# Zero-point sums of a quantised feed-forward layer: four 32-column matmuls side by side in place of full-width ones in sequence

## The diff under test

The sums are computed as four matmuls of 32 columns each, written to partitions 0, 32, 64 and 96. Strips 0, 2 and 3 take the high part of the input and strip 1 the low part, each with its own accumulation, where before both parts were added up in every copy. The sums are then stored over all 128 partitions (high parts in strips 0, 1 and 3, the low part of strip 2), and the table of scale times zero point has four copies (high, high, high, low). The matmul counts are 8 x 4 for 8 x 2 in the group sums and 28 x 4 for 28 x 2 in the hidden sums; the zero-point matmuls take 128 rows of the array where they took 72 or 92.

```diff
-COPIES = (0, 32, 64)
-GU_ROWS, DOWN_ROWS = COPIES[2] + GROUPS, COPIES[2] + IT
+STRIP = 32
+STRIP_PARTS, STRIP_SZ, HALF_STRIP = (0, 1, 0, 0), (0, 0, 0, 1), 2
+ROWS = STRIP * len(STRIP_PARTS)
...
-    for at in COPIES:
-        c16[:, C_ONES + IT - 1 + at] = -1.0
+    c16[:, C_ONES + IT - 1] = -1.0
...
-        def minus_ones(g, rows):
+        def minus_ones(g):
             at = C_ONES + IT - 1 - g
-            return c16[:, at:at + rows]
+            return c16[:, at:at + STRIP]
...
-                for copy, a in enumerate((0, 0, 1)):
+                for strip, a in enumerate(STRIP_SZ):
                     for name, to, rows in (("sz_gu", sz, GROUPS), ("sz_down", szd, IT)):
-                        sp.dma_start(to[COPIES[copy]:COPIES[copy] + rows, :], d[name][a]).then_inc(sz_copied, 16)
+                        sp.dma_start(to[STRIP * strip:STRIP * strip + rows, :], d[name][a]).then_inc(sz_copied, 16)
...
-                copy(sums_hi[0:rows, :], bank[SUM_BANK][0:rows, 0:T]).then_inc(sums_hi_done, 1)
-                copy(sums[0:rows, :], bank[SUM_BANK][0:rows, 0:T]).then_inc(sums_hi_set, 1)
+                copy(sums_hi[0:ROWS, :], bank[SUM_BANK][0:ROWS, 0:T]).then_inc(sums_hi_done, 1)
+                copy(sums[0:ROWS, :], bank[SUM_BANK][0:ROWS, 0:T]).then_inc(sums_hi_set, 1)
...
                 for g in range(GROUPS):
-                    for a in range(2):
-                        last = nc.tensor.matmul(bank[SUM_BANK][0:GU_ROWS, 0:T], minus_ones(g, GU_ROWS), x1s[a][:, g, :],
-                                                start=(g == 0 and a == 0), stop=(g == GROUPS - 1 and a == 1), skip_group_check=True)
+                    for strip, a in enumerate(STRIP_PARTS):
+                        last = nc.tensor.matmul(bank[SUM_BANK][STRIP * strip:STRIP * (strip + 1), 0:T], minus_ones(g), x1s[a][:, g, :],
+                                                start=(g == 0), stop=(g == GROUPS - 1), skip_group_check=True)
...
-                    last = nc.tensor.matmul(halves[chain(i)][:, half, :], sz[0:GU_ROWS, half * INNER + i * P:half * INNER + (i + 1) * P],
-                                            sums[0:GU_ROWS, :], start=False, stop=True, skip_group_check=True)
+                    last = nc.tensor.matmul(halves[chain(i)][:, half, :], sz[0:ROWS, half * INNER + i * P:half * INNER + (i + 1) * P],
+                                            sums[0:ROWS, :], start=False, stop=True, skip_group_check=True)
...
                 pe.wait_ge(h_lo, i + 1)
-                for a in range(2):
-                    last = nc.tensor.matmul(bank[SUM_BANK][0:DOWN_ROWS, 0:T], minus_ones(i, DOWN_ROWS), hs[a][i % 2],
-                                            start=(i == 0 and a == 0), stop=(i == IT - 1 and a == 1), skip_group_check=True)
+                for strip, a in enumerate(STRIP_PARTS):
+                    last = nc.tensor.matmul(bank[SUM_BANK][STRIP * strip:STRIP * (strip + 1), 0:T], minus_ones(i), hs[a][i % 2],
+                                            start=(i == 0), stop=(i == IT - 1), skip_group_check=True)
...
-                    nc.tensor.matmul(to[:, :], sums[0:DOWN_ROWS, t * P:(t + 1) * P], szd[0:DOWN_ROWS, h * 512:(h + 1) * 512],
+                    nc.tensor.matmul(to[:, :], sums[0:ROWS, t * P:(t + 1) * P], szd[0:ROWS, h * 512:(h + 1) * 512],
                                      start=False, stop=True, skip_group_check=True).then_inc(final_done, 1)
```

More of the change, by code:

```diff
@@ L73 @@
 C_IDENT, C_CAUSAL_Q, C_CAUSAL_K, C_SAME, C_DIAG, C_ONES = np.cumsum([0, P, 2 * P, SLOT, P, SLOT]).tolist()
-C16 = C_ONES + DOWN_ROWS + IT - 1
+C16 = C_ONES + STRIP + IT - 1
 def host_constants(half):
@@ L552, in low_wo @@
                 nc.gpsimd.tensor_tensor(wo[1][:, kt, :], wo_stage[kt % WO_RING], wo[0][:, kt, :], ALU.subtract).then_inc(wo_lo_pool, 1)
-            nc.gpsimd.memset(sz[0:GU_ROWS, :].bitcast(F32), 0.0).then_inc(sz_zeroed, 1)
-            nc.gpsimd.memset(szd[0:DOWN_ROWS, :].bitcast(F32), 0.0).then_inc(sz_zeroed, 1)
+            nc.gpsimd.memset(sz[0:ROWS, :].bitcast(F32), 0.0).then_inc(sz_zeroed, 1)
+            nc.gpsimd.memset(szd[0:ROWS, :].bitcast(F32), 0.0).then_inc(sz_zeroed, 1)
             nc.gpsimd.memset(power[:, :], -0.5).then_inc(pool_set, 1)
@@ L734, in _, with high_sums @@
                          scale=X1_SCALE).then_inc(x1_hi, 1)
-            def high_sums(n, rows):
+            def high_sums(n):
                 act.wait_ge(sums_done, n + 1)
-                copy(sums_hi[0:rows, :], bank[SUM_BANK][0:rows, 0:T]).then_inc(sums_hi_done, 1)
-                copy(sums[0:rows, :], bank[SUM_BANK][0:rows, 0:T]).then_inc(sums_hi_set, 1)
+                copy(sums_hi[0:ROWS, :], bank[SUM_BANK][0:ROWS, 0:T]).then_inc(sums_hi_done, 1)
+                copy(sums[0:ROWS, :], bank[SUM_BANK][0:ROWS, 0:T]).then_inc(sums_hi_set, 1)
             act.wait_ge(ratios_set, 1)
@@ L765, in _ @@
                 else:
-                    high_sums(0, GU_ROWS)
+                    high_sums(0)
             for pair in (1, 2):
@@ L773, in _ @@
                 if pair == 1:
-                    high_sums(1, DOWN_ROWS)
+                    high_sums(1)
             for h in range(2):
@@ L982, in zero_points @@
                     pe.wait_ge(sums_set, 1)
-                    pe.wait_ge(sz_copied, 96)
+                    pe.wait_ge(sz_copied, 16 * 2 * len(STRIP_SZ))
                 taken(("link", i, GROUPS - 1), LINK_BY[GROUPS - 1])
                 for half in range(2):
-                    last = nc.tensor.matmul(halves[chain(i)][:, half, :], sz[0:GU_ROWS, half * INNER + i * P:half * INNER + (i + 1) * P],
-                                            sums[0:GU_ROWS, :], start=False, stop=True, skip_group_check=True)
+                    last = nc.tensor.matmul(halves[chain(i)][:, half, :], sz[0:ROWS, half * INNER + i * P:half * INNER + (i + 1) * P],
+                                            sums[0:ROWS, :], start=False, stop=True, skip_group_check=True)
                 last.then_inc(bank_full, 1)
@@ L1288, in _, with low_sums @@
                     low_x1(t, h)
-            def low_sums(n, rows):
-                lo = slice(COPIES[1], COPIES[1] + rows)
+            def low_sums(n):
+                lo = slice(STRIP * HALF_STRIP, STRIP * (HALF_STRIP + 1))
                 dve.wait_ge(sums_hi_set, n + 1)
@@ L1315, in _ @@
                 else:
-                    low_sums(0, GROUPS)
+                    low_sums(0)
             for pair in (0, 3):
@@ L1321, in _ @@
                 if pair == 0:
-                    low_sums(1, IT)
+                    low_sums(1)
             def add_output(h):
```

## The computation

```python
def dequantize(imatrix, scales, zeros, group_size, out_dtype):   # group_size 128
    rs = jnp.repeat(scales, group_size, axis=0)
    rz = jnp.repeat(zeros, group_size, axis=0)
    return ((imatrix.astype(rs.dtype) - rz.astype(rs.dtype)) * rs).astype(out_dtype)
...
gate = jax.nn.silu(jnp.dot(x, gate_proj))       # x (4, 512, 1024), gate_proj (1024, 3584)
up = jnp.dot(x, up_proj)
return jnp.dot(gate * up, down_proj)            # down_proj (3584, 1024)
```

## Baseline

| | before |
|---|---|
| time, median of 2 (lowest to highest) | 358.94 us (358.46 to 359.41) |
| the profiled execution's time / its span | 358.59 us / 356.6 us |
| spans of the 8 cores | 352.8 to 356.6 us |
| mean granted clock | 0.948 to 0.954 |
| TensorE (PE) busy | 317.0 us, 89%, 2980 matmuls |
| VectorE (DVE) busy | 264.4 us, 74% |
| ScalarE (ACT) busy | 199.7 us, 56% |
| GpSimd (POOL) busy | 94.3 us, 26% |

### One profiled run, no edit

The page is one execution under the profiler, slowest core; times in us unless marked ns, Lnnn a source line. Parts: engine busy times, 40 slices in busy tenths (PEclk is TensorE's granted clock), DMA queues, the critical chain, the costliest instruction groups (busy, mean ns, idle before and its releaser), DMA issues.

```text
span 356.6 us, 7498 instructions; the slowest of 8 cores (352.8 to 356.6 us)
## 1 busy us (share of the span) xinstructions
PE 317.0 (89%) x2980; PEld 245.4 (69%) x2980; DVE 264.4 (74%) x569; ACT 199.7 (56%) x472; POOL 94.3 (26%) x135
## 2 busy tenths in 40 slices
PE   3965978999999999995788999999999999999980
PEld 1433855776776655543557888889888898888670
DVE  2769277766889977937256888888888888888855
ACT  4654332253558676213277676776767677676540
POOL 4005621253435333107002122221212122121223
PEclk9995996999999999996599999999999999999997
DMA  7999545024455835950999999999777910000003
GB/s 189 267 264 292 127 141 122 2 52 158 144 112 76 251 128 96 162 99 3 171 164 162 168 171 174 176 171 186 136 136 139 159 21 1 2 3 0 2 0 118
DMA packets 17536, 44.08 MB, mean 124 GB/s; under 512 B 2258, under 2 KB 10194, under 8 KB 15654
## 3 DMA queue, kind: packets, MB, share of 16 engines
q0 software_dynamic: 2016, 22.02, 36.0%
q1 hardware_dynamic: 15486, 21.59, 22.0%
HBM read 62.66 MB, written 2.97 MB: 184 GB/s over the span
## 4 chain that ended last, share of the span: by engine, by line
PE 64%; DMA 15%; DVE 7%; ACT 4%; SPq 3%; issue 3%; POOL 2%; POOLq 0%; ACTq 0%
PE bank L1003 27%; PE bank L1014 13%; PE bank L786 8%; DMA q_turned<-rope_stage 3%; DMA k_turned<-rope_stage 3%; PE bank L883 3%; DMA w_in<-woT 2%; DMA q_stack<-q_turned 2%; DMA x_space<-xT 2%; DMA w_in<-w_second 2%; PE bank L864 2%; PE bank L837 2%; PE bank L1022 2%; SPq L438 2%; PE bank L986 2%
## 5 line engine op out<-in xcount | busy, mean ns | idle before, releaser
L1296 DVE TENSOR_TENSOR bank<-bank,scales_in_sbuf 128x512 f32<-128x512 f32 x193 | 124.1, 693 | 24.0 <-PE bank L1003 22.2
L748 ACT ACTIVATE bank<-bank,scales_in_sbuf 128x256 f32<-128x256 f32 x278 | 106.8, 450 | 34.8 <-PE bank L1003 34.8
L1003 PE MATMUL bank<-q_stack,x_space 128*128 128x256 f16 x384 | 51.4, 273 | 0.1
L606 POOL CAST rope_stage<-k_stack 128x256 f16<-128x256 f32 x28 | 11.1, 395 | 135.9 <-DVE k_stack L1301 135.9
L709 ACT ACTIVATE x_space<-bank 128x448 f32<-128x448 f32 (+1 forms) x48 | 24.8, 526 | 34.4 <-PE bank L869 18.8
L1003 PEld LDWEIGHTS bank<-q_stack,x_space 128*128 128x128 f16 x384 | 37.1, 98 | 5.6 <-DVE bank L1296 1.1
L1003 PE MATMUL bank<-q_stack,wq_space 128*128 128x256 f16 x256 | 34.8, 272 | 0.0
L786 PE MATMUL bank<-x_space,wq_space 128*128 128x256 f16 x192 | 30.0, 289 | 5.0 <-DVE wq_space L1080 5.0
L1121 DVE TENSOR_REDUCE chunk_max<-bank 128x32 f32<-128x512 f32 x32 | 21.8, 687 | 11.2 <-PE bank L839 11.1
L1003 PEld LDWEIGHTS bank<-q_stack,wq_space 128*128 128x128 f16 x256 | 25.0, 98 | 3.0
L1014 PE MATMUL bank<-rope_stage,x_space 128*128 128x256 f16 x192 | 26.5, 273 | 0.0
(11 more groups left out here) (122 smaller groups left out, 571.8 us busy)
## 6 DMA issues: line engine op xcount, KB each, us to landing
x_space<-w POOLq DMA_DIRECT2D x6, 1536.0 KB, 22.5
wq_space<-w POOLq DMA_DIRECT2D x4, 1536.0 KB, 15.1
w_in<-woT SPq DMA_DIRECT2D x8, 512.0 KB, 6.9
slot_space<-w POOLq DMA_DIRECT2D x2, 1536.0 KB, 17.0
kv_space<-w POOLq DMA_DIRECT2D x2, 1536.0 KB, 15.7
w_in<-w_late SPq DMA_DIRECT2D x8, 320.0 KB, 5.6
x_space<-xT SPq DMA_DIRECT2D x8, 256.0 KB, 6.1
w_in<-w_second SPq DMA_DIRECT2D x8, 256.0 KB, 6.6
```

The source lines that it names most:

```text
L606: nc.gpsimd.tensor_copy(hs[0][i % 2], hidden[i % 2]).then_inc(h_hi, 1)
L748: last = nc.scalar.activation(part, part, ACT.Copy, scale=by[:, half:half + 1])
L1003: last = nc.tensor.matmul(halves[chain(i)][:, half, :], weights(i)[:, half * HID + g * P:half * HID + (g + 1) * P], x1s[a][:, g, :], start ...
L1296: nc.vector.tensor_tensor(halves[b], halves[b], over_tokens(by), ALU.mult).then_inc(dve_took, 1)
```

## Timing with the edit

Slower: a run takes 1.1% more time than it did.

The change made the kernel slower: ratio of its times to those of before 1.0106, 95% interval 1.0080 to 1.0132, which is +3.8 us on 358.85 us. The medians of all executions are 363.3 us (32 runs) against 358.85 us (31 runs). Both contain executions in which one die ran at a lower clock, and the ratio leaves these out.

A forecast was written before the change was run, and what follows sets the result against it. The prediction took TensorE to bound the feed-forward half. From 358.9 us it took 1.1 us for the hidden sums and 1.1 us for the group sums, giving 356.7 us, with a range of 354.4 to 359.2 us.

The forecast's parts named there:

- The wider copies and the two extra small loads add nothing on the path.: Outside the sums: the wider copies and two added loads were put at no time on the path.
- 40 ns saved per tile: Feed-forward hidden sums: 40 of 107 ns saved in each of 28 tiles, 1.1 us, bounds 0 and 3 us.
- four run together: Hidden sums: four narrow matmuls run at once, costing one place of 107 ns where two places took about 215.
- a stagger of 20 to 39 ns between the strips: Hidden sums: strips start 20 to 39 ns apart, so the last of four ends 60 to 117 ns behind the first.
- its own 9.7 us: Attention values: 64 narrow f32 instructions would need about 9.7 us in sequence, against 2.48 us seen.
- 1.6 us gained, 1.1 kept: Group sums: eight foursomes take 1.7 us in place of 3.4, gaining 1.6 us with stagger; 1.1 us counted after give-back.
- 0.4 us off for links at half clock: Links after the group sums: they then run at half clock, giving back 4 x 107 = 0.4 us.
- The strongest other side: Both sums: foursomes run one behind another, 6.0 us and 3.4 us more, 368 us; slower by over 2% had chance 0.04.

## Looking back

### Why the prediction was wrong

The prediction was 356.7 us, in a range of 354.4 to 359.2, and the kernel became slower by 3.8 us (ratio 1.0106, 1.0080 to 1.0132). "Wide" is a matmul of 72 to 128 columns here, "narrow" one of 32, and a foursome four narrow ones side by side.

**Main cause.** The change adds two loads, the fourth copy of the zero-point tables, to the DMA queue of the SP engine in the middle of attention. They hold up the landing of a store behind them, from 5.5 to 8.1 us after its issue (median of the cores), and with it the last loads of wo, the weights of attention's output projection. ScalarE waits for those in order, and TensorE stalls at 122 to 127 us in five cores where one did before. With the loads kept and every sum full-width again, the kernel was 1.0078 times the time of before (+2.8 us). With these two loads moved behind the wo loads that kernel was at 0.9957, and the whole change with the same move at 0.9999 (0.9930 to 1.0069). The rest of the 3.8 us is the feed-forward part: +2.5 us at the hidden sums and -1.4 us at the group sums. 2.5 - 1.4 + 2.7 = 3.8, where 2.7 is the remainder and 2.8 what the loads measured alone. The moves gained more than this, about 3.8 us in the whole change and 4.3 us with full-width sums (differences of ratios, good to some 2 to 3 us); that surplus is not explained.

The forecast was a gain of 2.2 us, so it missed by 6.0 us: 3.6 at the hidden sums (1.1 gained was forecast, 2.5 lost was measured), 2.7 at the loads (nothing was forecast), less 0.3 at the group sums.

**"The wider copies and the two extra small loads add nothing on the path."** This step failed: a term of 2.7 us was put at nothing, with no reason beyond "small". What counts is what stands behind the loads in the queue. The loads for the zero points issue up to 105 us, and the store of q_turned follows at 106; 9.0 us went by on core 7 until it had landed, against 5.1 before. The packets show it: each load into 8 rows goes as 8 packets of 14,336 bytes, mostly of about 1.8 us, and half of the store's 256 packets start only when the last of these has ended. One more such load means 8 more of them. Of the wider tables nothing is seen: with 128 rows in every zero-point matmul the tiles kept their 151.5 us.

**Hidden sums: 40 ns saved per tile, 1.1 us, "with bounds of 0 and 3 us".** This step failed too, and in its sign: +2.5 us, which is outside its bounds. The mechanism "four run together" was right, the four start within some 10 ns. The prediction feared a stagger of 20 to 39 ns between the strips, from attention's 64 narrow instructions in 2.48 us, 39 ns each, and there was none. By its own 9.7 us for them in sequence, four at a time take 2.4 us, or 38 ns each, so the 39 ns were the pace of four side by side and no sign of a stagger. In its place it missed the price of changing from wide to narrow matmuls and back. The foursome starts 0.20 us behind the last wide one, and the next wide one 0.22 us behind the foursome, so one foursome costs 0.42 - 0.107 = 0.315 us in the stream, against 0.215 for two wide ones. In attention 72 narrow instructions stand in one piece and share one way in and one way out. The way in could be read there before the change, on core 0 at full clock, 0.20 us from the last wide start to the first narrow one:

```profile
70.06 0.27 PE L839 MATMUL bank<-c16s 128*128 128x256 f16 x1
70.26 0.45 PE L849 MATMUL bank<-c16s,bias 128*32 128x128 f16 x5
```

With eight narrow matmuls in one place 27 tiles took 2.7 us more, 0.10 us for each added four. With the same four split over two places they took 9.2 us more, or 8.0 without the 1.2 us of the last tile, 0.30 us for each added place. So the price lies in the switch and not in the instruction. The Trainium skill, page "TensorEngine Tiling (Array Packing)", section "Tiling Modes", says that changing the tiling mode, unlike changing the tile, drains the engine. The traces agree, with about 0.21 us beyond the stream for in and out together at full clock.

**Group sums: 1.6 us gained, 1.1 kept.** The direction was right and the size somewhat low: the piece shrank from 3.41 to 1.83 us, and 1.4 us remained at the first hidden sum (start of the group sums to it 15.05 us against 16.5). The forecast took 0.4 us off for links at half clock and then counted 1.1, where 1.6 - 0.4 is 1.2; the links did run at half clock (granted clock 0.50), and 0.1 to 0.2 us was lost.

**The strongest other side**, foursomes one behind another for 368 us, did not happen. It named the wrong way to be slower: the hidden sums lost 2.5 us although the strips overlap, and a loss of about the same size arose in another stage.

### What to carry to other kernels

Narrow matmuls side by side pay when many stand together. Eight foursomes in one piece took 1.83 us where 16 wide matmuls took 3.41, at half clock; one foursome between wide matmuls cost more (0.315 us) than the two wide ones that it replaced (0.215). Two foursomes in one place cost about 0.42 us at full clock, and the four wide ones that they would replace 0.43 (an estimate, 4 x 0.107), so two are about where it breaks even. Count a place as its stream plus one switch in and out.

A load that nobody needs for long is not free: look at what is issued behind it in the same queue, which engine takes that in order, and what else this engine owes. Look at its shape too: 112 KB in 8 long rows went as 8 packets of about 1.8 us each, while the 128 KB store behind it went in 256 short ones. With full-width sums the two loads cost 2.8 us (ratio 1.0078, 1.0020 to 1.0136), and moving them behind the urgent ones brought the changed kernel level with the one before (0.9999, 0.9930 to 1.0069).

### What the runs showed of the hardware

- From a wide matmul to a narrow foursome 0.20 us and back 0.22 us at the full clock of 2.4 GHz, against 0.107 between wide ones of 256 columns; the narrow loads were not begun ahead of the switch (0.21 us of idle before them). Two narrow matmuls cost what four did, four more 0.10 to 0.12 us.
- At the half clock (1.2 GHz) 32 narrow matmuls of 256 columns, four at a time, took 1.83 us including the way out, against half of 3.41, or 1.71 us, for the stream alone.
- Two loads of 112 and 56 KB into 8 and 28 rows, issued in under 1 us, delayed the landing of a 128 KB store behind them by 2.6 us (median of 8 cores); with them moved away it was 5.8 us, in two kernels. The long packets account for most of it: 8 more packets of 14,336 bytes, at most 8 under way at a time and 1.8 us each on core 7. The rest, some 0.8 us, would be the 56 KB load (28 packets of 2,048 bytes); this split is an estimate. The Trainium skill, page "DMA: Bandwidth & Descriptors", section "Why a DMA increments its semaphore by 16 and not by 1", says that a transfer uses the largest number of DMA engines, up to 16, that divides the slowest dimension of both of its sides; for 8 rows that would be 8 engines, an estimate by that rule. The traces agree as far as they go: 8 long packets at a time, and half of the store's packets behind them. The engine that carried a packet is not in them.
